# Another order of the jobs between the second MLP and the last attention, and stages at both ends, in a four-layer conditioned sequence kernel

### What does this kernel compute?

```python
x = L0(x, t)   # y += gate_a * s5(ln(y) * (1 + scale_a) + shift_a); y += gate_ff * mlp(modulated ln(y))
x = L1(x, t)   # x += attn(film(rmsnorm(x))) (one head);  x += mlp(film(rmsnorm(x)))
# L2: low-rank adapter, maps of rank 8 made from t
w = gelu(ln(t) @ W1 + b1) @ W2 + b2
a1, bb1, a2, bb2 = split(w, 4)
y = gelu((x @ a1) @ bb1)
x = (y @ a2) @ bb2 + x
# L3: attention with 16 heads of 16, between two conditioned norms
h = gamma(t) * ln(x) + beta(t)
q, k, v = split(h @ Wqkv.T + bqkv)
att = softmax(q @ k.T) / 16
h1 = (att @ v) @ Wp.T + bp + x
out = gamma(t) * ln(h1) + beta(t) + h1
```

### What does the change do?

Between the second MLP and the steps, `a1` and `g` of sequence 1 come ahead of the first max job, max jobs follow at other places, one more of them stands ahead of `n3` (9 instead of 8), and the turn of the first unit's maxima comes after the last Q/K job and one max job, ahead of the value jobs. At the start the copy of the first condition rows (`nr`) and the last norm's rows of sequence 0 (`gk`) come ahead, the gate rows (`gg`) come later, `ad` 2 comes ahead of `ws` 0, and GpSimd's part of the second sequence's variances (`sq`) follows the first scan product. At the end the closing norm is cut into `ea` (everything that needs no reciprocal deviation) and `eb`, `st` and `ea` of the third half move ahead into the last steps, the first of the two terms of the last four tiles' projection is issued ahead of the last heads, and the last half is stored in two quarters.

The dispatch tables, in which the new names are entered, are left out here.

```diff
@@ -102,9 +102,9 @@
 
 
 assert NLCH == 8 and TWO == P // GCOL
-SCHED = [("nn", 0), ("ba", 0), ("n0", 0), ("gg", 0), ("sx", 1), ("bu", 0), ("cg", 0), ("as", 0), ("bu", 1), ("gr", 0), ("gg", 1),
+SCHED = [("nr", 0), ("nn", 0), ("gk", 0), ("ba", 0), ("n0", 0), ("sx", 1), ("bu", 0), ("gg", 0), ("sq", 1), ("cg", 0), ("as", 0), ("bu", 1), ("gr", 0), ("gg", 1),
          ("an", 0), ("nn", 1), ("ya", 0), ("n0", 1), ("ad", 0), ("gc", 0), ("cg", 1), ("y0", 0), ("yn", 0), ("ad", 1), ("bu", 2),
-         ("gk", 0), ("ws", 0), ("bu", 3), ("yn", 1), ("gk", 1), ("ad", 2), ("lr", 0), ("bg", 0), ("ma", 0), ("ya", 1), ("lr", 1),
+         ("ad", 2), ("ws", 0), ("bu", 3), ("yn", 1), ("gk", 1), ("lr", 0), ("bg", 0), ("ma", 0), ("ya", 1), ("lr", 1),
          ("y0", 1), ("mb", 0)]
 FIRST = mlps(0, "m", {0: [None, ("ws", 1), ("yn", 2), ("yn", 3), None, ("lr", 2)], 4: [("lr", 3)], 6: [("gb", 0)],
                       8: [None, None, None, ("lr", 4)], 11: [("lr", 5)], 13: [("lr", 6)], 16: [None, None, None, ("lr", 7)]},
@@ -118,9 +118,10 @@
                NTILE + 8: [("qk3", 2), ("qk3", 3)]})
 SCHED += SECOND[:1] + [("ws", 3), ("ao", 1)] + SECOND[1:]
 SCHED = [x for x in SCHED if x]
-SCHED += [("x2", 1), ("qk3", 4), ("mx", 0), ("a1", 1), ("qk3", 5), ("mx", 1), ("g", 1), ("qk3", 6), ("mx", 2), ("a2", 1), ("qk3", 7),
-          ("mx", 3), ("f2", 1), ("v3", 0), ("mx", 4), ("v3", 1), ("mx", 5), ("v3", 2), ("fn", 1), ("v3", 3), ("mx", 6), ("mx", 7), ("n3", 1)]
-EARLY = 8
+SCHED += [("x2", 1), ("qk3", 4), ("a1", 1), ("g", 1), ("qk3", 5), ("mx", 0), ("qk3", 6), ("mx", 1), ("a2", 1), ("mx", 2), ("mx", 3),
+          ("f2", 1), ("qk3", 7), ("mx", 4), ("v3", 0), ("mx", 5), ("v3", 1), ("fn", 1), ("mx", 6), ("v3", 2), ("mx", 7), ("v3", 3),
+          ("mx", 8), ("n3", 1)]
+EARLY = 9
 
 
 def turn_step(m):
@@ -130,25 +131,26 @@
 
 TURN = {turn_step(m): m for m in range(1, NUNIT)}
 SOLO = turn_step(NUNIT - 1) + 1
-SCHED += weave([("qk3", QJOBS + j) for j in range(QJOBS)], [("mx", EARLY + j) for j in range(QJOBS)])
-EARLY += QJOBS
-SCHED += [("mx", EARLY), ("v3", TWO), ("tm", 0), ("mx", EARLY + 1), ("v3", TWO + 1), ("mx", EARLY + 2), ("v3", TWO + 2),
-          ("mx", EARLY + 3), ("v3", TWO + 3)]
-SCHED += [("mx", n) for n in range(EARLY + 4, LEAD)]
+SCHED += weave([("qk3", QJOBS + j) for j in range(QJOBS - 1)], [("mx", EARLY + j) for j in range(QJOBS - 1)])
+EARLY += QJOBS - 1
 assert UNIT == EARLY
+SCHED += [("qk3", 2 * QJOBS - 1), ("mx", EARLY), ("tm", 0)]
+SCHED += weave([("v3", TWO + j) for j in range(TWO)], [("mx", EARLY + 1 + j) for j in range(TWO)])
+SCHED += [("mx", n) for n in range(EARLY + 1 + TWO, LEAD)]
 AFTER = {SOLO + 2 * j + i: [(("p3a", "p3")[i], j)] for j in range(TWO - 1) for i in range(2)}
-AFTER[SOLO + TWO - 1] += [("st", 0), ("end", 0)]
-AFTER[SOLO + TWO] += [("eh", 0)]
+AFTER[SOLO + TWO - 1] += [("st", 0), ("end", 0), ("ea", 0)]
+AFTER[SOLO + TWO] += [("eb", 0)]
 AFTER[SOLO + TWO + 1] += [("hd", NUNIT - 2)]
 AFTER[SOLO + TWO + 2] = [("hx", NUNIT - 2), ("p3a", TWO - 1)]
-AFTER[SOLO + TWO + 3] = [("p3", TWO - 1), ("st", 1), ("eh", 1)]
+AFTER[SOLO + TWO + 3] = [("p3", TWO - 1), ("st", 1), ("ea", 1), ("eb", 1)]
 AFTER[SOLO + TWO + 4] = [("p3a", TWO), ("p3", TWO)]
-AFTER[SOLO + TWO + 5] = [("p3a", TWO + 1), ("p3", TWO + 1)]
+AFTER[SOLO + TWO + 5] = [("p3a", TWO + 1), ("p3", TWO + 1), ("st", NC), ("ea", NC)]
 assert max(AFTER) < NSTEP - 1 and SOLO + TWO > NT * (NUNIT - 1)
 for n in range(NSTEP):
     SCHED += [("step", n)] + AFTER.get(n, [])
-SCHED += [("hd", NUNIT - 1), ("hx", NUNIT - 1), ("st", NC), ("eh", NC)]
-SCHED += [(part, TWO + j) for j in range(TWO // NC, TWO) for part in ("p3a", "p3")] + [("st", NC + 1), ("end", 1), ("eh", NC + 1)]
+SCHED += [("p3k", 2 * TWO - 1), ("hd", NUNIT - 1), ("hx", NUNIT - 1), ("eb", NC)]
+SCHED += [(part, TWO + j) for j in range(TWO // NC, TWO) for part in ("p3a", "p3")]
+SCHED += [("st", NC + 1), ("end", 1), ("ea", NC + 1), ("eb", NC + 1)]
 
 
 def turned(b, stage):
@@ -413,7 +415,7 @@
         SUMS, HN = S2[:, 0:HALF], S2[:, HALF:2 * HALF]
         RS, RSR = C2[:, HALF:HALF + UNIT], C2[:, HALF + UNIT:HALF + 2 * UNIT]
         UOS = [UO[:, :], TG[:, :]]
-        OG = flat(XN[:, 1])[:, 0:HALF].rearrange("p (t d) -> p t d", t=TPC)
+        OG = flat(XN[:, 1])[:, NT * D - HALF:].rearrange("p (t d) -> p t d", t=TPC)
 
         def parts(j):
             return PARTS[j % NPARTS // 2][:, j % 2]
@@ -706,12 +708,13 @@
                                      ).then_inc(s_nmrow[m % 4], 16)
                 if c == 0 and gg >= 1 and gg + 2 < B * NG:
                     stack(gg + 3)
-            for b in range(B):
-                for c in range(NC):
-                    sp.wait_ge(s_fin, b * NC + c + 1)
-                    sp.dma_start(out[b, c * HALF:(c + 1) * HALF, :].rearrange("(t p) d -> p t d", p=P),
-                                 XN[:, b, c * TPC:(c + 1) * TPC, :]).then_inc(s_out, 16)
-            sp.wait_ge(s_out, 16 * B * NC)
+            done = [(b, c * TPC, TPC) for b in range(B) for c in range(NC)]
+            done = done[:-1] + [(B - 1, NT - TPC, TPC // 2), (B - 1, NT - TPC // 2, TPC // 2)]
+            for i, (b, t, n) in enumerate(done):
+                sp.wait_ge(s_fin, i + 1)
+                sp.dma_start(out[b, t * P:(t + n) * P, :].rearrange("(t p) d -> p t d", p=P), XN[:, b, t:t + n, :]
+                             ).then_inc(s_out, 16)
+            sp.wait_ge(s_out, 16 * len(done))
 
 
         @block.gpsimd
@@ -798,6 +801,8 @@
                     t = slice(h * TPC, (h + 1) * TPC)
                     po.wait_ge(s_sum, h + 1)
                     po.tensor_scalar(NB[:, b, t], MV[:, b, t, 0], -1.0 / D, None, ALU.mult).then_inc(s_mean, 1)
+
+            def first_squares(b):
                 for h in range(NC):
                     t = slice(h * TPC, (h + 1) * TPC)
                     po.wait_ge(s_mean, h + 1)
@@ -940,10 +945,11 @@
                 for h in range(NC):
                     act.wait_ge(s_rstd, NORM[("n0", b)] * NC + h + 1)
                     half_normalised(b, h)
-                    if b == 0 and h == 0:
-                        n = GCOL * len(GROUPS[0])
-                        act.wait_ge(s_rowf, 1)
-                        act.activation(GR[0][0:n], PD[0:n, 0, :], ACT.Copy).then_inc(s_rowe, 1)
+
+            def first_rows(_):
+                n = GCOL * len(GROUPS[0])
+                act.wait_ge(s_rowf, 1)
+                act.activation(GR[0][0:n], PD[0:n, 0, :], ACT.Copy).then_inc(s_rowe, 1)
 
             def first_sums(b):
                 for h in range(NC):
@@ -1145,8 +1151,10 @@
             pe.wait_ge(s_tin, 16)
             pe.wait_ge(s_win[0], 32)
             cond_rows(PD[:, 0, :], 0).then_inc(s_rowf, 1)
-            pe.wait_ge(s_rowe, 1)
-            cond_columns(PD[:, 3, :], 0).then_inc(s_colf, 1)
+
+            def first_columns(_):
+                pe.wait_ge(s_rowe, 1)
+                cond_columns(PD[:, 3, :], 0).then_inc(s_colf, 1)
 
             def d_banks_free():
                 pe.wait_ge(s_cole, 1)
@@ -1154,13 +1162,14 @@
 
             def gates(b):
                 if b == 0:
-                    pe.wait_ge(s_ctxb, 1)
                     pe.wait_ge(s_win[1], 16)
                 o = abank(b, "gg")
                 repeated_row(o[:, 0:D], b, "gate_a", D)
                 repeated_row(o[:, D:2 * D], b, "gate_ff", D).then_inc(s_afull, 1)
 
             def last_rows(b):
+                if b == 0:
+                    pe.wait_ge(s_ctxb, 1)
                 repeated_row(abank(b, "gk"), b, "gamma", HALF).then_inc(s_afull, 1)
 
             def state_maps(b):
@@ -1493,6 +1502,17 @@
                     i = pe.matmul(PD[:, o + h, :], QS[rows, slot(gg), jj, q0:q0 + P],
                                   KS[rows, slot(gg), jj, kc * HALF:(kc + 1) * HALF], start=True, stop=True)
                 i.then_inc(s_mfull, 1)
+
+            def p3_ahead(part):
+
+                b, j = divmod(part, TWO)
+                n = DJ[(b, "p3", j)]
+                heads_out_stored(pe, (B * NG - 2) * NC + j // (TWO // NC))
+                pe.wait_ge(s_dev, n - 3)
+                for u in range(2):
+                    t = 2 * j + u
+                    pe.matmul(PD[:, n % 4, u * D:(u + 1) * D], XT[:, b, 0, t * P:(t + 1) * P], WP3[:, 0, :],
+                              start=(u == 0), stop=False)
 
             def turn_max(m):
                 pe.wait_ge(s_nmc, m + 1)
@@ -1554,6 +1574,7 @@
                 if n == SOLO - 1:
                     hold["d"] = lambda: pe.wait_ge(s_mred, len(MJ))
                 if n == NSTEP - 1:
+                    p3_ahead(2 * TWO - 2)
                     times_v(n)
 
             def heads_turned(m):
@@ -1574,9 +1595,10 @@
 
             def p3_half(o, b, j, u):
                 t = 2 * j + u
-                for k in range(KB):
+                ahead = b == B - 1 and j >= TWO // NC
+                for k in range(int(ahead), KB):
```

(21 more changed lines are left out.)

### What did one profiled run look like?

The page is one execution under the profiler, slowest core; times in us unless marked ns, Lnnn a source line. Parts: engine busy times, 40 slices in busy tenths (PEclk is TensorE's granted clock), DMA queues, the critical chain, the costliest instruction groups (busy, mean ns, idle before and its releaser), DMA issues.

```text
span 897.0 us, 13283 instructions
## 1 busy us (share of the span) xinstructions
PE 842.5 (94%) x4978; PEld 524.3 (58%) x4978; DVE 664.7 (74%) x1139; ACT 460.1 (51%) x840; POOL 227.3 (25%) x377
## 2 busy tenths in 40 slices
PE   5989999999999999999978979999999999999992
PEld 4648878968977998887825433333333333334341
DVE  7986567666537668647428879999999999999366
ACT  4644332143332453333222248788878888887760
POOL 4442512202002103102011620232333333333311
PEclk9999999999999999999969989999999999999997
DMA  8602222110000000000586700504050505000011
GB/s 316 238 24 81 86 96 96 48 48 5 1 1 1 1 1 1 2 1 1 173 181 143 282 1 3 89 22 91 21 90 21 91 20 99 24 22 20 25 47 48
DMA packets 29364, 57.40 MB, mean 64 GB/s; under 512 B 7213, under 2 KB 15137, under 8 KB 29299
## 3 DMA queue, kind: packets, MB, share of 16 engines
q1 hardware_dynamic: 22580, 44.40, 18.8%
q0 software_dynamic: 6720, 12.15, 4.7%
HBM read 39.26 MB, written 14.91 MB: 60 GB/s over the span
## 4 chain that ended last, share of the span: by engine, by line
PE 77%; DVE 10%; ACT 4%; DMA 4%; issue 2%; POOL 2%; SPq 0%; DVEq 0%; ACTq 0%; POOLq 0%
PE PA L1511 14%; PE PA L1522 13%; PE PD L1318 9%; PE PA L1296 8%; PE PA L1244 7%; PE PD L1493 6%; PE PA L1399 5%; PE PD L1369 4%; DVE NMX L2023 1%; PE PA L1389 1%; PE PA L1237 1%; PE PD L1578 1%; DMA STKR<-qk_terms 1%; DMA row_sums<-TG 1%; DVE ST L1676 1%
## 5 line engine op out<-in xcount | busy, mean ns | idle before, releaser
L2023 DVE TENSOR_REDUCE NMX<-PD 128x2 f32<-128x1024 f32 x256 | 302.1, 1221 | 26.3 <-PE PD L1493 21.8
L1101 ACT ACTIVATE R<-PA 128x512 f32<-128x512 f32 x512 | 267.2, 602 | 70.0 <-PE PA L1511 68.3
L1511 PE MATMUL PA<-STKR 50*128 50x512 f32 x512 | 184.0, 451 | 3.5 <-ACT R L1101 2.5
L1511 PEld LDWEIGHTS PA<-STKR 50*128 50x128 f32 x512 | 82.0, 186 | 150.8 <-ACT R L1101 140.5
L1493 PE MATMUL PD<-STKR 48*128 48x512 f32 x512 | 148.7, 454 | 8.3 <-DVE NMX L2023 4.5
L1037 ACT ACTIVATE R<-PA,VEC 128x512 f32<-128x512 f32 x64 | 43.8, 688 | 104.0 <-PE PA L1296 91.5
L1318 PE MATMUL PD<-WHR,HSR 128*128 128x256 f32 x512 | 95.3, 285 | 0.5 <-DVE HSR L1896 0.5
L1318 PEld LDWEIGHTS PD<-WHR,HSR 128*128 128x128 f32 x512 | 82.0, 191 | 6.1 <-issue 2.1
L1296 PE MATMUL PA<-XSR,WHR 128*128 128x512 f32 x256 | 81.2, 398 | 3.9 <-issue 2.0
L1493 PEld LDWEIGHTS PD<-STKR 48*128 48x128 f32 x512 | 60.8, 187 | 34.7 <-issue 14.4
L1318 PE MATMUL PD<-WLR,HSR 128*128 128x256 f32 x256 | 72.4, 283 | 0.0
(11 more groups left out here) (286 smaller groups left out, 1187.9 us busy)
## 6 DMA issues: line engine op xcount, KB each, us to landing
STKR<-qk_terms SPq DMA_DIRECT2D x32, 384.0 KB, 8.7
R<-in_l_w SPq DMA_DIRECT2D x8, 1024.0 KB, 5.1
W<-in_w SPq DMA_DIRECT2D x4, 1024.0 KB, 10.4
qk_terms<-PARTS SPq DMA_DIRECT2D x8, 512.0 KB, 3.0
qk_terms<-PARTS POOLq DMA_DIRECT2D x8, 512.0 KB, 3.6
S<-row_reciprocals POOLq DMA_DIRECT2D x56, 64.0 KB, 2.2
X<-in_x SPq DMA_DIRECT2D x4, 512.0 KB, 8.6
qk_terms<-PARTS SPq DMA_DIRECT2D x8, 256.0 KB, 4.2
```

The costliest lines, as they stand in the source:

```text
L1101: act.activation(PB[:, n % 2, j, :], PA[:, e % NEB, :], ACT.Exp).then_inc(s_exp3, 1)
L1511: pe.matmul(PA[:, e % NEB, :], KS[rows, slot(gg), jj, kt * P:(kt + 1) * P], QS[rows, slot(gg), jj, c * HALF:(c + 1) * HALF], start=True, s ...
L2023: ve.tensor_reduce(out, PD[:, o:o + NROW, :], axis=AX_X, op=ALU.max, negate=True).then_inc(s_mred, 1)
```

### What were the times without the change?

| | before |
|---|---|
| median of 3 runs | 900.69 us |
| the profiled execution | 898.89 us, its span 897.0 us |
| busy: PE, DVE, ACT, POOL | 842.5, 664.7, 460.1, 227.3 us |
| mean granted TensorE clock | 0.977 |
| chain that ended last, by engine | PE 77%, DVE 10%, ACT 4%, DMA 4% |
| busy in 445 to 460 us of the span | PE 11.18, DVE 3.48 us, granted clock 0.79 |
| busy in 460 to 475 us | PE 11.71, DVE 5.16 us, granted clock 0.76 |
| busy in 880 to 890 us | PE 2.64, DVE 9.72 us |

### Faster or slower?

Change in run time: -2.3%.

The change makes the kernel 2.3% faster: 880.54 us, median of 4 runs (880.20 to 880.76), against 901.34 us before, in 4 runs beside it; the ratio is 0.9771, with a 95% interval of 0.9754 to 0.9788. The forecast was 888.5 us with 884.0 to 893.0 as the range, so the kernel is faster than the range allows. The two profiled executions, 898.89 us before and 880.76 us after, have spans of 897.0 and 878.9 us, 18.1 us apart.

A forecast was written before the change was run, and what follows sets the result against it. TensorE was taken to bound the kernel nearly everywhere, but VectorE to pace where the change acts. 900.7 - 7.5 (middle) - 4.3 (end) - 1.2 (start) = 887.7 us; with 0.8 us kept back 888.5 us, range 884.0 to 893.0.

The forecast's parts named there:

- I take 1.2 us: Start: half of four gate-row matmuls of 1.73 us and one copy leave the chain, for 1.2 us less.
- the table of angles still paces VectorE: Start: VectorE stays paced by the table of angles though matmuls and a copy leave the chain; gain taken as 1.2 us.
- The middle: Second MLP to steps: a1 and g run during the 3.82 us wait, the turn finds its maxima reduced; 7.5 us less.
- the adapter about 4 us earlier: After the second MLP: the adapter, feeding the norm and the second sequence's Q/K jobs, comes about 4 us earlier.
- The clock should hold: After the second MLP: with the wait filled, the low clock, where four projection matmuls took 3.75 us instead of 1.88, should not return.
- The steps follow unchanged: Attention steps after the turn of the maxima: claimed to follow unchanged, with no term in the sum.
- The end: Kernel's end, VectorE the limit: third half's norm pieces move into idle time, projection halves, smaller last store; 4.3 us less.
- its reserve: End: 0.8 us kept back for VectorE work that now delays the last heads, giving 888.5 us.
- The way to a slower kernel: Second Q/K series: low clock throughout, eight jobs 1.9 us more each, 15 us against 13 us gains; 903 us, slower 0.03.

### Why the forecast fell short

The kernel is faster because TensorE and, at the end, VectorE wait less in three places. At the start 7.5 us went, 5.3 of them through one small VectorE copy that now comes ahead of long work; between the second MLP and the attention steps 7.5 us went, most of them (34.2 to 36.0 us to the second Q/K series instead of 39.3 to 41.8) because two adapter jobs run in a wait for a load; at the end 4.3 us went, since part of a norm moved into VectorE's idle time. The steps gave 1.2 us back.

**The main cause of what it missed is one job at the start.** Between the start and the first MLP the kernel gained 7.5 us, where the forecast had 1.2. Before, VectorE copied the adapter's turned hidden row (`ad` 2) behind a weight split of 2.57 us and a whole scan job; TensorE, which needs the row for the adapter's first job (`lr` 0), stood for 3.77 us and was then granted its low clock for a time, which made the way from there to the first MLP 16.1 us instead of 14.4. With this job alone moved ahead of the split the kernel before went from 899.8 to 894.2 us, and with it alone put back the changed kernel took 887.8 us instead of 880.5. The step of the forecast that failed is the term "I take 1.2 us" for the start: it was taken from the gate-row matmuls on the chain of waits, "the table of angles still paces VectorE", and `ad` 2 was not in it. The chain shows what the time went through, VectorE's split and scan among them, but not that the copy released by it could stand ahead of them; the line of TensorE's timeline that says it, 3.77 us idle before `lr` 0 until VectorE's copy, was not used. The term also halved the matmuls: the 1.73 us on the chain were one group of four, the last norm's rows of the first sequence, and all of it left. That was worth 1.7 us: with those rows put back alone the kernel took 883.2 us, and in the trace, counted from the first condition columns, the first MLP began 57.6 us later instead of 55.9. It was worth nothing while `ad` 2 stayed late: TensorE then only stood 5.51 us instead of 3.77.

**The middle was right in its mechanism, and its size fits.** The forecast had 7.5 us up to the steps, by running `a1` and `g` of the second sequence in the wait for the stacked terms and by turning the maxima once they are reduced; 7.5 us were measured in the two profiled executions. With the whole middle as before the kernel took 888.6 us, with `a1` and `g` alone ahead 884.4 us. In the traces the second Q/K series starts 34.2 to 36.0 us behind the second MLP in the five kernels with `a1` and `g` ahead, and 39.3 to 41.8 us behind it in the three without; turn and max jobs at their new places then give 1.3 to 1.6 us more (34.2 us to the steps instead of 35.5 to 35.8). That it came out at 7.5 exactly is in part luck, since the first of these stretches varies by 1.8 us with the same order. The forecast had the adapter about 4 us earlier: counted from the second MLP `a1` comes 4.6 us earlier and `g` 9.5, of which 6.2 reached the second series. "The clock should hold" was too strong: a group of four Q/K matmuls at 3.44 us and one at 3.75 still ran at the low clock, and it was 0.86 in that stretch where it was 0.80.

**"The steps follow unchanged" was wrong by 1.2 us.** They took 349.2 us instead of 348.0. The granted clock was 0.51 over their first 12.5 us, so a second group of value matmuls took 1.93 us instead of 1.06. With the middle as before the steps took 347.9 us; with `a1` and `g` alone ahead they already took 349.5, and so it is in all traces: 349.2 to 349.5 us in the five with `a1` and `g` ahead, 347.8 to 348.0 in the three without. So the loss comes with that part and not with the place of the turn. In the traces of before and of the change TensorE stands for the same times ahead of its second step (1.32, three times about 0.63, then 1.60 us), so these waits don't explain it, and why the low level then lasts longer stays open.

**The end was right in size, its reserve only in part in the reason.** The forecast moved statistics, scaling and shift of the third half, 4.3 us, to where VectorE is idle; 4.3 us were measured from the last score matmul on. With these pieces put back alone the stretch was 4.6 us longer. The forecast kept 0.8 us back because the moved VectorE work would delay the last heads. They do come later, by 0.6 us (4.30 us from the last score matmul to their reciprocal, after 3.66), but with that VectorE work put back it is still 4.09 us: only 0.2 us are VectorE's, and 0.4 stay with TensorE, where four projection matmuls of 1.13 us now stand on each side of the last value matmuls. Those matmuls ahead and the smaller last store shortened nothing: with both in and the norm's pieces put back, the end took 24.3 us against 24.0 before, and from VectorE's last operation to the end it was 3.7 us after 3.8.

**The way to a slower kernel did not happen.** It had the low clock through the whole second Q/K series, 15 us. The eight jobs ran at 1.88 to 1.99 us each, and the clock of that stretch was 0.98.

The sum by the traces is 7.5 + 7.5 - 1.2 + 4.3 = 18.1 us, 5.9 more than forecast. The medians are 20.8 us apart. The other 2.7 us are not in the two traces: the profiled execution of before took 898.9 us and the timed runs beside it 899.6 to 902.2, while the change's took 880.2 to 880.8; over all its runs here the kernel before took 896.8 to 902.3 us, and the change was timed in one set of 4 runs only. Traces of one order differ by up to 1.8 us ahead of the second Q/K series alone, with the granted clock, and by 1.4 us in when `x` lands. Of this rest nothing more is shown.

### What carries over to other kernels?

Ahead of a forecast on a new order of jobs, list the idle times before the instructions of the engine that bounds the kernel, with their releasers, over each stretch that the diff touches, and ask of each whether the releasing operation was late itself or only stood behind others in its engine's order. A small copy that feeds the bounding engine belongs ahead of long work that feeds nobody yet: here 0.15 us of VectorE behind 2.57 us of weight split and a scan cost 5.3 us. Shortening the work ahead of such a wait brings nothing until the wait itself is gone, and the gap of 3.77 us in TensorE's work cost 1.7 us more behind it, through the clock. Where one order's traces differ among themselves, as the stretch behind the second MLP does by 1.8 us, a term is sized from several traces and not from one pair.

### What did the runs show of the hardware?

A wait costs TensorE more than its length. After 3.77 us of idle time eight transposes took 1.87 us instead of 1.09, and from `lr` 0, the adapter's first job, to the first MLP it was 16.1 us against 14.4 without the wait; after 5.51 us of idle time, in the changed kernel with `ad` 2 put back, it was 16.9. The Trainium skill, "TensorE: Matmul & The Clock Gate", section "What's actually happening", has the throttled clock as the default that activity releases. The traces agree: over 60 to 70 us of the span the granted clock, which mixes the levels of 1.2 and 2.4 GHz there, was 0.83 before, 0.66 with the wait of 5.51 us, and 1.00 with the change.

GpSimd's work on a large tile can stretch VectorE's. GpSimd's product of the first scan, 128x512, lay over one operation of VectorE before (it ran from 32.93 to 34.19) and over another after; VectorE's timeline before, GpSimd's before, VectorE's after, and GpSimd's after:

```profile
...
29.38 0.68 DVE L1781 TENSOR_TENSOR GB<-GB,WA 128x512 f32<-128x512 f32 x1
...
32.95 1.79 DVE L1745 SCALAR_TENSOR_TENSOR C<-C,R 128x512 f32<-128x512 f32 x1
...
```

```profile
...
32.93 1.26 POOL L846 TENSOR_TENSOR R<-R,S 128x512 f32<-128x512 f32 x1
...
```

```profile
...
29.17 1.53 DVE L1803 TENSOR_TENSOR GB<-GB,WA 128x512 f32<-128x512 f32 x1 [0.15 <-ACT GB L974]
...
33.59 0.75 DVE L1767 SCALAR_TENSOR_TENSOR C<-C,R 128x512 f32<-128x512 f32 x1
...
```

```profile
...
28.38 1.78 POOL L851 TENSOR_TENSOR R<-R,S 128x512 f32<-128x512 f32 x1 [3.31 <-DVE R L1880]
...
```

Before, the gate addition (L1781) took 0.68 us and a table level (L1745) 1.79; after, the same two took 1.53 and 0.75: the collision moved, by 0.85 and 1.04 us, and did not go away. The Trainium skill, "SBUF — State Buffer", section "Who interferes with whom", describes a port pair that the two share, where the later one stands until the earlier is done; the traces agree as far as the addition, begun at 29.17, ended at 30.70, 0.54 us behind the end of GpSimd's product at 30.16, which is most of its own 0.68 us, and the table level of before ended 0.55 us behind the product of before.

The load of `x` doesn't land at the same time in each execution: its second half was there for the statistics by 10.88 us in one profiled execution and only at 12.26 in another, with the same loads ahead of it. This reaches the first MLP undiminished: in three kernels whose start is that of the change the statistics begin at 10.88, 11.58 and 11.78 us, and the first MLP at 71.93, 72.59 and 72.80. So a difference of a microsecond at the start of two traces says nothing until it is counted from the first operation behind the load.
